# A block's summed orders loaded back in two parts, seven eighths ahead of the last four steps, with another order of stages

### Which function is being tuned?

```python
coeff = complex(xi[..., 0], xi[..., 1]) * sqrt_eig
x = einsum('nlm,mlk->nkm', coeff, pct)        # Legendre sum: table pct is 64 MB
h = irfft(x, n=512, axis=-1, norm='forward')
h = h + attn(layernorm(h))     # q, k, v: matmul, causal conv of 4 taps, silu; delta rule; gate; projection
h = h + ffn(layernorm(h))      # ternary gate and up, silu(gate) * up, down
```

### What does the change do?

The load of a unit's orders is cut in two. `ze.u`, for units 0 to 2, loads orders 0 to 111 as soon as the first 14 pairs of steps of that block are stored. `z.u` loads the other 16 orders once all 16 pairs are. Unit 3 has no `ze`, and its `z` issues both parts. Each part adds 16 to the semaphore, so all waits count 32 a unit. In the new order `ze.0 ze.1` stand together after step 30 of block 0, `z.0 z.1` after step 32, and `ze.2` two steps before the end of block 1; many other stages are moved by some places.

```diff
@@ -49,6 +49,7 @@
 L_PAIRS, H_PAIRS = L_STEPS // 2, H_STEPS // 2
 LEGENDRE_BANKS = (4, 5)
 T_RING, S_RING = 3, 2
+EARLY_ORDERS = P - 4 * GROUPS
 X_CUTS = [0, 32, 96, 176, ORDERS]
 
 
@@ -57,19 +58,19 @@
...
-L m L L setup m L m L L L m L L m m m L m L L m m L L L m m m L L L L m L m m L L L L m L L m L a L L m m a m L a a L a L a a a
-z.0 a dft0.0 a dft1.0 nx.0 L m a L xt.0 a L k0.0 ba.0 L k1.0 L a z.1 sk.0 bb.0 q0.0 q1.0 a L decay.0 sq.0 L v0.0 L v1.0 L ss.0 L a
-sv.0 kk.0 L a vt.0 norm.0 gk.0 qk.0 L gate1.0 t0.0 gq.0 L ct1.0 L tct1.0 lb.0 a dft0.1 ct2.0 L a tct2.0 a dft1.1 ct3.0 L nx.1 L
-cr.0 gate0.0 tct3.0 xt.1 ct4.0 L k0.1 tct4.0 ba.1 L k1.1 ct5.0 bb.1 q0.1 tct5.0 L q1.1 sk.1 sq.1 L L v0.1 ct6.0 L decay.1 tct6.0
-cr.1 v1.1 w0.0 w1.0 L a oa.0 o.0 L ss.1 og.0 L qk.1 kk.1 ot.0 norm.1 gq.1 L lb.1 gk.1 m L sv.1 h0.0 L L t0.1 h1.0 ln.0 m L vt.1
-ct1.1 L ny.0 gate0.1 tct1.1 yt.0 ct2.1 z.2 m gate1.1 tct2.1 m dft0.2 dft1.2 ct3.1 tct3.1 F nx.2 ct4.1 tct4.1 xt.2 F ct5.1 ba.2
...
+setup m m L L L a m a m L L L m L L L L L L L m m m L L L L L m L L m L L L m m L m m m L L m m L L m m a L a m L a a ze.0 ze.1 L
+a L a a z.0 z.1 a dft0.0 dft1.0 L L nx.0 a xt.0 m m k0.0 L a ba.0 a L k1.0 a L L bb.0 q0.0 q1.0 L sq.0 v0.0 L sk.0 decay.0 v1.0
+kk.0 ss.0 L a L a sv.0 qk.0 norm.0 gk.0 L vt.0 gate1.0 gq.0 t0.0 dft0.1 L lb.0 ct1.0 L tct1.0 a dft1.1 L nx.1 ct2.0 L tct2.0
+gate0.0 ct3.0 L tct3.0 xt.1 ct4.0 L tct4.0 k0.1 ct5.0 L ba.1 L k1.1 cr.0 a sk.1 q0.1 L L q1.1 tct5.0 L a sq.1 v0.1 ct6.0 L tct6.0
+L bb.1 v1.1 w0.0 w1.0 oa.0 og.0 ss.1 o.0 L L kk.1 sv.1 L a ot.0 decay.1 lb.1 qk.1 norm.1 gq.1 cr.1 gk.1 L L m h0.0 L t0.1 h1.0 m
+ct1.1 vt.1 ze.2 L L ln.0 ny.0 gate0.1 tct1.1 yt.0 ct2.1 z.2 m gate1.1 m tct2.1 dft0.2 dft1.2 ct3.1 tct3.1 nx.2 F ct4.1 tct4.1 xt.2
...
@@ -498,7 +499,7 @@
         pair = 0
         for s in range(L_STEPS):
             if s == H_STEPS:
-                sp.wait_ge(z_loaded[0], 16)
+                sp.wait_ge(z_loaded[0], 32)
             lg.load(sp, s)
             if s == T_RING - 1:
                 for dst, src in const_srcs:
@@ -545,7 +546,7 @@
             if u == 0:
                 pe.wait_ge(const_loaded, 16 * len(const_srcs))
             job = f"dft{i}"
-            pe.wait_ge(z_loaded[pair_of(u)], 16 * (block_of(u) + 1))
+            pe.wait_ge(z_loaded[pair_of(u)], 32 * (block_of(u) + 1))
             bank_free(pe, job, u)
             orders = z_in(u).rearrange("p (c n e k) -> p c n e k", c=2, n=TT, e=2)
             for e in range(2):
@@ -790,14 +791,23 @@
                 if lg.copier_stores(s // 2):
                     lg.store(act, s // 2)
 
-        def load_z(u):
+        def orders_back(u, of):
+            at = sl(pair_of(u) * R // PAIRS, R // PAIRS)
+            act.dma_start(z_in(u)[of, :], z[block_of(u), of, at, :].rearrange("x r k -> x (r k)")).then_inc(z_loaded[pair_of(u)], 16)
+
+
+        def early_z(u):
             if block_of(u):
                 job_filled(act, "norm", u - 1)
-                legendre_over(act)
-            else:
-                lg.wait_stored(act, H_PAIRS)
-            at = sl(pair_of(u) * R // PAIRS, R // PAIRS)
-            act.dma_start(z_in(u), z[block_of(u), :, at, :].rearrange("x r k -> x (r k)")).then_inc(z_loaded[pair_of(u)], 16)
+            lg.wait_stored(act, H_PAIRS * block_of(u) + EARLY_ORDERS // (2 * GROUPS))
+            orders_back(u, slice(0, EARLY_ORDERS))
+
+        def load_z(u):
+            if u == UNITS - 1:
+                job_filled(act, "norm", u - 1)
+                orders_back(u, slice(0, EARLY_ORDERS))
+            lg.wait_stored(act, H_PAIRS * (block_of(u) + 1))
+            orders_back(u, slice(EARLY_ORDERS, P))
 
         def attention_piece(n):
             raw_is_loaded(act, "a", n)
@@ -957,7 +967,7 @@
             nc.scalar.activation(t["hid_hi"][:, f_at(f, r) % FFN_RING, :], acc["u"][:, f_at(f, r) % 2, 0, :],
                                  ACT.Copy).then_inc(sems["hid_hi"], 1)
 
-        one = dict(setup=setup, L=legendre, z=load_z, a=attention_piece, m=piece, dft0=lambda u: dft(0, u), dft1=lambda u: dft(1, u),
+        one = dict(setup=setup, L=legendre, ze=early_z, z=load_z, a=attention_piece, m=piece, dft0=lambda u: dft(0, u), dft1=lambda u: dft(1, u),
                    xt=xt, sk=lambda u: swish("k", u), sq=lambda u: swish("q", u), sv=lambda u: swish("v", u), ss=squares, ba=ba_job,
                    decay=decay_exp, gate0=lambda u: gate_job(0, u), gate1=lambda u: gate_job(1, u), t0=t0, vt=vt,
                    w0=lambda u: w_copy(0, u), w1=lambda u: w_copy(1, u), o=o_job, ot=ot, yt=yt)
```

More of the change, by code:

```diff
@@ L64 @@
-cr.1 v1.1 w0.0 w1.0 L a oa.0 o.0 L ss.1 og.0 L qk.1 kk.1 ot.0 norm.1 gq.1 L lb.1 gk.1 m L sv.1 h0.0 L L t0.1 h1.0 ln.0 m L vt.1
-ct1.1 L ny.0 gate0.1 tct1.1 yt.0 ct2.1 z.2 m gate1.1 tct2.1 m dft0.2 dft1.2 ct3.1 tct3.1 F nx.2 ct4.1 tct4.1 xt.2 F ct5.1 ba.2
-k0.2 k1.2 sk.2 tct5.1 bb.2 q0.2 q1.2 ct6.1 decay.2 tct6.1 v0.2 F v1.2 w0.1 w1.1 m o.1 kk.2 sq.2 oa.1 qk.2 sv.2 og.1 ss.2 m d
-norm.2 z.3 gq.2 gk.2 gate0.2 F m lb.2 dft0.3 d ot.1 m vt.2 r.2 h0.1 d t0.2 m h1.1 ct1.2 F tct1.2 ln.1 dft1.3 gate1.2 ct2.2 F
@@ L68 @@
[L68 to L71, removed]
@@ L72 @@
-d d F d F d F d F F d d F F d F d d F d E d d
+setup m m L L L a m a m L L L m L L L L L L L m m m L L L L L m L L m L L L m m L m m m L L m m L L m m a L a m L a a ze.0 ze.1 L
+a L a a z.0 z.1 a dft0.0 dft1.0 L L nx.0 a xt.0 m m k0.0 L a ba.0 a L k1.0 a L L bb.0 q0.0 q1.0 L sq.0 v0.0 L sk.0 decay.0 v1.0
+kk.0 ss.0 L a L a sv.0 qk.0 norm.0 gk.0 L vt.0 gate1.0 gq.0 t0.0 dft0.1 L lb.0 ct1.0 L tct1.0 a dft1.1 L nx.1 ct2.0 L tct2.0
+gate0.0 ct3.0 L tct3.0 xt.1 ct4.0 L tct4.0 k0.1 ct5.0 L ba.1 L k1.1 cr.0 a sk.1 q0.1 L L q1.1 tct5.0 L a sq.1 v0.1 ct6.0 L tct6.0
@@ new lines @@
+L bb.1 v1.1 w0.0 w1.0 oa.0 og.0 ss.1 o.0 L L kk.1 sv.1 L a ot.0 decay.1 lb.1 qk.1 norm.1 gq.1 cr.1 gk.1 L L m h0.0 L t0.1 h1.0 m
+ct1.1 vt.1 ze.2 L L ln.0 ny.0 gate0.1 tct1.1 yt.0 ct2.1 z.2 m gate1.1 m tct2.1 dft0.2 dft1.2 ct3.1 tct3.1 nx.2 F ct4.1 tct4.1 xt.2
+F ct5.1 ba.2 k0.2 k1.2 sk.2 bb.2 tct5.1 q0.2 q1.2 ct6.1 decay.2 tct6.1 v0.2 F v1.2 w0.1 w1.1 m oa.1 o.1 sq.2 ss.2 m z.3 og.1 d
+kk.2 sv.2 qk.2 norm.2 gq.2 gate0.2 lb.2 gk.2 ot.1 m F dft0.3 d m r.2 vt.2 h0.1 d t0.2 m h1.1 ct1.2 ln.1 F tct1.2 dft1.3 gate1.2
@@ new lines @@
+ct2.2 F nx.3 tct2.2 F d ct3.2 xt.3 F tct3.2 ba.3 k0.3 k1.3 bb.3 ct4.2 m d m tct4.2 q0.3 q1.3 decay.3 v0.3 d ct5.2 sk.3 d tct5.2 F
+ct6.2 v1.3 sq.3 tct6.2 m d F w0.2 ny.1 w1.2 ss.3 m o.2 oa.2 sv.3 kk.3 norm.3 lb.3 qk.3 gk.3 og.2 gq.3 F vt.3 ot.2 d yt.1 gate0.3 F
+h0.2 d t0.3 d ct1.3 F tct1.3 h1.2 F gate1.3 d ct2.3 ln.2 F tct2.3 F d F d ct3.3 F tct3.3 d F ny.2 d ct4.3 d F F tct4.3 d F yt.2
+ct5.3 d r.3 F tct5.3 d F ct6.3 d tct6.3 d F w1.3 w0.3 F oa.3 d o.3 og.3 d F d ot.3 F h0.3 F d F h1.3 ln.3 d F d ny.3 F d F yt.3 d
@@ L73 @@
+d F d F F d F d F d F d F d d F F d d F F E d d d d
 """
```

### Where does the old version spend its time?

One profiled execution on the slowest core, in us unless ns is written; L12 is line 12 of the kernel. 1 busy time (PEld: TensorE's weight loads), 2 busy tenths in 40 slices (PEclk: granted clock), 3 DMA queues, 4 the chain that ended last, 5 costly groups with the idle time before them and its releaser, 6 DMA issues.

```text
span 578.1 us, 12488 instructions; the slowest of 8 cores (568.2 to 578.1 us)
## 1 busy us (share of the span) xinstructions
PE 471.7 (82%) x4788; PEld 356.6 (62%) x4788; DVE 332.9 (58%) x855; ACT 295.8 (51%) x821; POOL 232.6 (40%) x310
## 2 busy tenths in 40 slices
PE   0446565564379699999899999999999999999996
PEld 0335444443258587887577976688776777566662
DVE  1423632225267525565476988888836676578674
ACT  1035444135237533466356776476745666556773
POOL 2122441225120342007443077662355565366664
PEclk9955555555599899999898999999999999999999
DMA  8999999998699999688520012100000000100100
GB/s 235 326 336 334 331 335 338 333 334 267 202 323 327 322 298 338 219 298 298 182 79 1 2 24 69 39 1 1 2 2 1 37 1 1 38 2 0 38 2 36
DMA packets 19899, 91.78 MB, mean 159 GB/s; under 512 B 3776, under 2 KB 6208, under 8 KB 11520
## 3 DMA queue, kind: packets, MB, share of 16 engines
q1 hardware_dynamic: 14640, 74.73, 38.6%
q0 software_dynamic: 4240, 13.90, 7.5%
q10 hardware_dynamic: 960, 2.36, 1.4%
HBM read 86.78 MB, written 4.19 MB: 157 GB/s over the span
## 4 chain that ended last, share of the span: by engine, by line
PE 53%; DMA 20%; DVE 11%; issue 7%; ACT 5%; POOL 4%; SPq 1%; DVEq 0%; ACTq 0%; POOLq 0%
DMA table<-in_table 20%; PE bank L529 12%; PE bank L724 10%; PE bank L238 9%; PE bank L738 6%; PE bank L553 3%; PE bank L631 2%; PE bank L563 2%; DVE ch_k L1149 2%; PE bank L676 1%; DVE acc_u L1245 1%; PE bank L664 1%; POOL acc_u L1343 1%; DVE ch_v L1149 1%; PE bank L674 1%
## 5 line engine op out<-in xcount | busy, mean ns | idle before, releaser
L238 PE MATMUL bank<-table,x_scaled 128*32 128x128 f32 x2048 | 96.4, 345 | 57.5 <-DMA table<-in_table 39.6
L238 PEld LDWEIGHTS bank<-table,x_scaled 128*32 128x32 f32 x2048 | 74.3, 137 | 74.2 <-issue 72.8
L1354 POOL DMA_DIRECT2D w_raw<-in_w_all x49 | 27.4, 559 | 149.4 <-DVE w_below L1032 100.1
L1343 POOL TENSOR_TENSOR acc_g<-acc_g 128x256 f32<-128x256 f32 x44 | 37.1, 843 | 64.1 <-DVE acc_g L1245 63.9
L724 PE MATMUL bank<-yt_hi,w_ternary 128*128 128x256 f16 x264 | 60.2, 274 | 0.9 <-DVE ch_v L1149 0.8
L724 PE MATMUL bank<-yt_lo,w_ternary 128*128 128x256 f16 x264 | 60.0, 274 | 0.0
L246 ACT ACTIVATE z_stage<-bank 128x512 f32<-128x512 f32 x32 | 19.1, 596 | 76.4 <-PE bank L238 76.4
L1245 DVE SCALAR_TENSOR_TENSOR acc_g<-bank,w_scale,acc_g 128x256 f32<-128x256 f32 x88 | 38.5, 478 | 32.6 <-ACT acc_g L946 32.6
L529 PE MATMUL bank<-xt_hi,wa_hi 128*128 128x256 f16 x192 | 52.4, 273 | 0.0
L529 PE MATMUL bank<-xt_hi,wa_lo 128*128 128x256 f16 x192 | 52.3, 272 | 0.0
L529 PE MATMUL bank<-xt_lo,wa_hi 128*128 128x256 f16 x192 | 52.3, 272 | 0.0
(11 more groups left out here) (210 smaller groups left out, 1156.4 us busy)
## 6 DMA issues: line engine op xcount, KB each, us to landing
table<-in_table SPq DMA_DIRECT2D x64, 1024.0 KB, 9.4
w_raw<-in_w_all POOLq DMA_DIRECT2D x53, 256.0 KB, 7.6
x_in<-in_x SPq DMA_DIRECT2D x1, 2056.0 KB, 11.8
out<-h SPq DMA_DIRECT2D x8, 256.0 KB, 2.1
z<-z_stage SPq DMA_DIRECT2D x112, 16.0 KB
z_tok<-z ACTq DMA_DIRECT2D x3, 512.0 KB, 4.5
dft_sb<-in_dft SPq DMA_DIRECT2D x1, 512.0 KB, 22.4
w_tok<-z ACTq DMA_DIRECT2D x1, 512.0 KB, 7.5
```

The costliest lines, as they stand in the source:

```text
L238: mm = self.nc.tensor.matmul(out, flat[:, j, m * R:m * R + GROUP], table[:, i, j, :], start=(j == 0 and m > 0), stop=(j == J - 1), tile_po ...
L1343: nc.gpsimd.tensor_tensor(first, first, second, ALU.add).then_inc(sems[f"{kind}_sum"], 1)
L1354: pool.dma_start(raw_of(kind, i), w_all[A_PIECES + i if kind == "m" else i]).then_inc(raw_loaded[n % RAW_RING], 16)
```

### How long did it take before?

| What | Value |
|---|---|
| Time, median of 3 runs | 579.35 us (577.96 to 580.77) |
| Profiled execution: its own time, span | 579.93 us, 578.1 us |
| Spans of the 8 cores | 568.2 to 578.1 us |
| TensorE (PE) busy | 471.7 us, 82% |
| VectorE, ScalarE, GpSimd busy | 332.9, 295.8, 232.6 us |
| Bytes moved | 91.78 MB, mean 159 GB/s |
| Chain that ended last | PE 53%, DMA 20%, DVE 11%, issue 7% |

### What was predicted before the run?

Transfers were taken to bound TensorE to the end of the table stream, TensorE itself from 225 us on. The terms 3.7 + 1 - 1 + 0.5 = 4.2 us led from 579.35 to 575.0 us, range 569.0 to 581.0.

### Faster or slower?

Slower: a run takes 0.76% more time than it did.

The changed kernel takes 583.8 us (median of 10 runs, 581.54 to 586.97), the kernel before 579.3 us in the same comparison. The ratio is 1.0076, with a 95% interval of 1.0056 to 1.0095, so it is slower by 0.76%, about 4.4 us.

A forecast was written before the change was run, and what follows sets the result against it.

The forecast's parts named there:

- The new order of stages: Order of stages over the whole kernel: priced at 0.5 us gained, with an uncertainty of some 3 us.
- The last pair's stores: End of block 0: stores from 143.14 us and the load's issue at 147.51 us were to stay unchanged.
- Pair 13: Before block 0 ends: taken as stored at about 129.5 us, so seven eighths of the load can leave earlier.
- The way to the other side: Block 0's end: stores behind 896 KB, ScalarE blocks, TensorE gaps, about 583 us; slower by over 0.5% had chance 0.13.
- A small load: After block 0's last store: 64 KB takes 3 us, landing near 150.5 instead of 154.2 us, gaining 3.7 us.
- Early traffic that meets the last tables: Last table loads of block 0: meeting the early loads was to cost about 1 us.
- A shorter hole: After the first block boundary: all later work shifts by what is left of the gain, since TensorE is busy.
- Loading unit 1 in the hole: Between blocks 0 and 1: unit 1's load moves away from the busy table stream, gaining about 1 us.

### Why was the prediction wrong?

The forecast was 575 us, 4.2 us faster, and the kernel became 4.4 us slower. The main cause is one word of the new order. `setup`, which waits for the constants, moved from behind the third Legendre step to the head. With that word alone moved back, the changed kernel's ratio to the kernel before fell from 1.0076 to 0.9995; with that word alone moved to the head, the kernel before rose to 1.0045.

- **The new order of stages was priced at 0.5 us gained, with an uncertainty of some 3 us.** This is the step that failed most, and it was priced from no row. The new order alone, with whole loads, had a ratio of 1.0048. In the changed kernel ScalarE waited 28.4 us in one piece for the constants and copied the first pair at 33.1 us instead of 24.3 us (the slowest core of each profile). SyncE stores that pair ahead of the next table loads in its program, so the loads left from 35.12 us instead of 28.76 us. From 25 to 50 us the transfer engines moved 262 to 302 GB/s, by core, and with setup back 329 to 336 GB/s. On the mean of the cores the last step of block 0 ended at 148.2 us instead of 142.3, and 4.0 of these 5.9 us came back with setup. All other moves of the new order together show no effect on the time, since what they lose ahead of the first transform they seem to win back behind it: with setup back the ratio is 0.9995, and with the split alone in the old order 1.0004.
- **The last pair's stores were to stay as they are, and with them the time at which the last load leaves.** This failed by itself. Stores and following load took 4.1 + 6.5 us before and 7.2 + 3.4 us after (means of 8 cores): the load gave 3.1 us and the stores took 3.1 us. The early loads (448 KB for each of units 0 and 1) left ScalarE only 2.3 us ahead of those stores (147.1 and 149.4 us) and from the same queue, and the later of them was still in flight for 5.1 us. With half the early bytes the stores took 5.5 us in the order before, with all of them 7.7 us, with none 4.1 us. That bytes still in flight delay the stores is shown. That it is the order within the queue is not: issued from SyncE's queue the same loads delayed the stores less (5.4 us), but they also left 7.5 us ahead and overlapped the stores for only 1.8 us. The Trainium skill, DMA: Bandwidth & Descriptors, section "Queues, rings and completion order", says that each transfer engine consumes a queue's descriptors in ring order. The traces agree with that rule as far as the delay grows with the bytes ahead; they would look alike if the stores only shared the engines with these bytes.
- **Pair 13, the last one that the early loads need, was taken as stored at about 129.5 us.** That is where the issue of its stores ends, and not where they land. Where SyncE waited for these stores, it went on only 9 to 13 us after their first issue, by core. This is one reason why little room is left for the early loads.
- **The way to the other side was stores behind 896 KB in ScalarE's queue, for about 583 us.** The stores were delayed, and the time came close, but by luck: the delay does not account for the loss. The split alone, in the old order, had it (7.7 us) and a ratio of 1.0004. It consumed the forecast gain and no more.
- **A small load was to land in 3 us.** Nearly right: 3.4 us on the mean, 3.2 on the slowest core.
- **Early traffic that meets the last tables was to take 1 us back.** This was not seen: with the split alone the last step of block 0 ended at 142.2 us, against 142.3 us before.
- **A shorter hole was to shift the later work, since TensorE is busy.** The reasoning held in the old order. With the split for unit 0 alone TensorE's hole between block 0 and the first transform shrank from 11.3 to 9.3 us, the transform came 2.3 us earlier (151.3 against 153.6 us) and the ratio was 0.9968, about 1.8 us. In the changed kernel the transform came 6.3 us later and the time grew by only 4.4 us, so the new order made up some of it later.
- **Loading unit 1 in the hole was to be worth about 1 us.** This was not seen. The kernel with half the early bytes, in which unit 1 was loaded whole at its old place, had a ratio of 0.9968, and the one with both early loads 1.0004. Their intervals meet, and they also differ in the bytes ahead of the stores, so the term by itself stays open.

Open are the other 1.9 us by which block 0 ends late once setup is back. Why setup at the head costs more in the new order than in the old one is seen in the traces, though no run tests it. In the new order four weight pieces instead of one stand between ScalarE's first two copies, and on the slowest core it waited 5.9 us for the weights of one of them. So the second copy came at 45.4 us, and the table loads behind it left at 47.5 us. With setup at the head of the old order these came at 35.4 and 38.4 us, and the stream caught up (means of 8 cores).

### What carries over to other kernels?

When engines run through one ordered list, look up every moved stage that waits for a transfer and ask what stands behind it: a wait that costs nothing behind the first copies can starve a stream that another engine feeds. A load issued early in the queue that also carries the last stores is not free while its bytes are still in flight, as those stores land later; move fewer bytes ahead, and measure the stores' landing and not only the load's. Price a reordering by its first differing stages, near the start of the kernel too, not by a symmetric margin.

### What was not expected of the hardware?

- Four 16 KB stores took 4.1 us with nothing early in ScalarE's queue, 5.5 us behind 448 KB and 7.7 us behind 896 KB (means of 8 cores): 1.4 us for the first 448 KB and 2.1 us for the second.
- Stores in the queue of a busy stream land late. With the early loads issued by SyncE, pair 13's four 16 KB stores, issued from 131.87 us amid 1 MB table loads, had not landed when SyncE came to wait for them, and held it until 143.78 us.
- TensorE's granted clock was at 0.50, the lower level (1.2 GHz), in the hole (145 to 149 us), and at full speed from 225 us on in both kernels. Over the whole execution the mean of the 8 cores was 0.895 in the changed kernel and 0.889 in the kernel before, so no loss by the clock shows.
